# Another order of steps on four engines of a fused attention and MLP kernel

## The edit

The lists of steps of TensorE, VectorE, ScalarE and GpSimd have another order, and some steps work on another tile of the turn: the transposes of x1 and the scores of self attention move to the end of a turn for a tile one younger, the cross scores and the query projection ahead of them move to the next turn. The two halves of the scores stand next to each other on TensorE as before. VectorE's list has five stages, and six turns stand ahead of the loop on every engine. Waits are added where the new order no longer implies them. `norm0` multiplies by the reciprocal sum with a tensor_tensor over a broadcast operand in place of a tensor_scalar.

```diff
--- before.py
+++ after.py
@@ -40,7 +40,7 @@
 FF = 688
 FT = -(-FF // P)
 FC = FF // 2
-STAGES = 4
+FIRST = 6
 TILES = PAIRS + 1
 EPS = 1e-6
 MASKED = -1e30
@@ -240,7 +240,7 @@
             if not (isinstance(v, int) and v <= 0):
                 eng.wait_ge(s, v)
-        def turns(eng, body, first=STAGES, stages=STAGES):
+        def turns(eng, body, stages, first=FIRST):
@@ -337,7 +337,7 @@
                 do(fetch, 0)
                 do(store, 4)
-            turns(sp, body, stages=STAGES + 1)
+            turns(sp, body, 5)
             for p in range(2):
                 sp.wait_ge(h2_stored[p], 16 * (PAIRS // 2))
@@ -427,6 +427,8 @@
                 gp.tensor_copy(scal[p][:, 2:4], mask_tab[:, bass.ds(2 * j, 2)]).then_inc(scal_done, 1)
             def rstd_h1(j, p):
+                for h in range(2):
+                    after(pool, p2_done[h], j - 1)
                 root(ss2, rstd2[p], v2, ss2_done, v2_done, rstd2_done, j + 1)
             def rotate2(j, p):
@@ -460,16 +462,16 @@
                                  ALU.mult).then_inc(kexp2_done, 1)
             def body(do):
-                do(rstd_fused, 1)
+                do(expand_self, 2)
+                do(slot_of, 3)
+                do(rstd_h1, 3)
                 do(rstd_x1, 1)
                 do(expand_cross, 2)
-                do(slot_of, 2)
                 do(rotate2, 1)
-                do(rstd_h1, 2)
                 do(fuse, 0)
-                do(expand_self, 1)
-
-            turns(pool, body)
+                do(rstd_fused, 0)
+
+            turns(pool, body, 4)
             for p in range(2):
@@ -567,36 +569,44 @@
             def x_high(j, p):
                 act.wait_ge(xcT_loaded[p], 8 * (j - p) + 16)
+                after(act, mz_ready, j)
                 sc.activation(xhi[:, :], xcT[p][:, 0:D], ACT.Copy).then_inc(xhi_done, 1)
             def exp0(j, p):
                 act.wait_ge(nmax0_done, j + 1)
+                after(act, p0n_done, j)
                 for b in range(2):
                     r = slice(64 * b, 64 * b + 64)
                     last = sc.activation(p0[r, r], B[0][r, 0:SEQ], ACT.Exp, bias=nmax0[r, :], accum_out=sum0[r, :])
                 last.then_inc(p0_done, 1)
             def context_high(j, p):
+                after(act, mz_ready, j)
                 copy(achi[:, :], B[0][:, SEQ + P:SEQ + 2 * P], acT_ready, j + 1, achi_done)
             def tanh(j, p):
                 act.wait_ge(mz_ready, j + 1)
+                after(act, gmc_done, j)
                 sc.activation(th[:, :], B[2][:, D:2 * D], ACT.Tanh, scale=0.5).then_inc(th_done, 1)
             def square_fused(j, p):
+                after(act, v0_done, j)
                 square(fused, fused_done, j + 1, junk, ss0, ss0_done)
             def square_x1(j, p):
+                after(act, v1_done, j)
                 square(x1[p], x1_done, j + 1, junk, ss1, ss1_done)
             def x1_high(j, p):
+                after(act, qkv_ready[2], j)
                 copy(x1hi[:, :], B[0][:, 0:D], x1T_ready, j + 1, x1hi_done)
             def l_of(c, bank):
                 def step(j, p):
                     act.wait_ge(scal_done, 2 * j + 2)
+                    after(act, (q_evac, k_evac, v_evac)[c], j)
                     act.wait_ge(qkv_ready[c], j + 1)
                     sc.activation(l_part[:, c * D:(c + 1) * D], B[bank][:, D:2 * D], ACT.Copy, scale=scal[p][:, 1:2]).then_inc(lpart_done[c], 1)
                 return step
@@ -604,9 +614,12 @@
             l_of_q, l_of_k, l_of_v = l_of(0, 1), l_of(1, 2), l_of(2, 1)
             def copy_kT(j, p):
+                after(act, kexp_done, j)
                 copy(kT[:, :], B[5][:, D:2 * D], qkT_ready, j + 1, kT_copied)
             def copy_qT(j, p):
+                for h in range(2):
+                    after(act, s_sc[h], j)
                 copy(qself[:, :], B[5][:, 0:D], qkT_ready, j + 1, qT_copied)
             def copy_ckT(j, p):
@@ -618,6 +631,7 @@
                 act.wait_ge(ckv_ready, j + 1)
+                after(act, pv2_ready, 2 * (j - 1))
                 for b in range(2):
                     for r in range(2):
                         last = sc.activation(heads(vbd2[p][b][:, :], CHD + 1)[64 * r:64 * r + 64, :, r, 0:CHD],
@@ -669,39 +683,39 @@
                 sc.activation(mlp_hi[:, bass.ds(j * MLP_PART, MLP_PART)], mlp_raw[p][:, :], ACT.Copy).then_inc(rawhi_done, 1)
             def body(do):
-                do(copy_cv, 2)
-                do(square_fused, 1)
-                do(copy_ckT, 2)
+                do(l_of_v, 2)
+                do(square_h1, 3)
+                do(copy_h1T, 3)
+                do(mlp_high, 0)
+                do(square_x1, 1)
+                do(x_high, 0)
+                do(copy_cqT, 3)
+                do(exp_self(0), 2)
+                do(l_of_k, 1)
+                do(exp_self(1), 2)
+                do(exp0, 0)
+                do(split_qkv(0), 0)
+                do(copy_pT(0), 2)
+                do(l_of_q, 1)
+                do(split_dense, 1)
+                do(copy_pT(1), 2)
                 do(exp_cross(0), 3)
-                do(mlp_high, 0)
-                do(l_of_v, 2)
+                do(context_high, 0)
                 do(exp_cross(1), 3)
                 do(copy_p2T(0), 3)
-                do(x1_high, 1)
-                do(exp_self(0), 2)
-                do(x_high, 0)
                 do(copy_p2T(1), 3)
-                do(exp_self(1), 2)
-                do(copy_pT(0), 2)
-                do(square_x1, 1)
-                do(split_dense, 1)
-                do(copy_pT(1), 2)
-                do(exp0, 0)
-                do(split_qkv(0), 0)
+                do(tanh, 0)
                 do(split_qkv(1), 0)
+                do(att_high, 2)
+                do(square_fused, 0)
+                do(copy_qT, 1)
+                do(copy_kT, 1)
                 do(catt_high, 3)
-                do(l_of_k, 1)
-                do(att_high, 2)
-                do(l_of_q, 1)
-                do(context_high, 0)
-                do(copy_h1T, 2)
-                do(square_h1, 2)
-                do(copy_cqT, 2)
-                do(tanh, 0)
-                do(copy_kT, 1)
-                do(copy_qT, 1)
-
-            turns(act, body)
+                do(copy_ckT, 1)
+                do(copy_cv, 1)
+                do(x1_high, 0)
+
+            turns(act, body, 4)
             def square_row(s, p):
@@ -864,16 +878,19 @@
             def max0(j, p):
                 dve.wait_ge(s0_ready, j + 1)
+                after(dve, p0_done, j)
                 ve.tensor_reduce(nmax0[:, :], B[0][:, 0:SEQ], AX.X, ALU.max, negate=True).then_inc(nmax0_done, 1)
             def norm0(j, p):
                 dve.wait_ge(p0_done, j + 1)
                 ve.reciprocal(rs0[:, :], sum0[:, :]).then_inc(rs0_done, 1)
                 dve.wait_ge(rs0_done, j + 1)
-                ve.tensor_scalar(p0n[:, :], p0[:, :], rs0[:, 0:1], None, ALU.mult).then_inc(p0n_done, 1)
+                after(dve, p0T_ready, j)
+                ve.tensor_tensor(p0n[:, :], p0[:, :], rs0[:, :].to_broadcast([P, P]), ALU.mult).then_inc(p0n_done, 1)
             def copy_p0T(j, p):
                 dve.wait_ge(p0T_ready, j + 1)
+                after(dve, acT_ready, j)
                 ve.tensor_copy(p0T[:, :], B[0][:, SEQ:SEQ + P]).then_inc(p0T_copied, 1)
             def context_low(j, p):
@@ -925,6 +942,7 @@
             def rotate(j, p):
                 dve.wait_ge(rot1_done, j + 1)
                 dve.wait_ge(rot2_done, 2 * j + 2)
+                after(dve, qkT_ready, j)
                 ve.tensor_tensor(qkr[:, :], rot1[:, :], rot2[:, :], ALU.add).then_inc(qkr_done, 1)
             def shift_self(h):
@@ -970,39 +988,39 @@
                 ve.tensor_tensor(mlp_lo[:, part], mlp_raw[p][:, :], mlp_hi[:, part].bitcast(F32), ALU.subtract).then_inc(rawlo_done, 1)
             def body(do):
-                do(shift_cross(1), 3)
+                do(mlp_low, 1)
+                do(add_dense, 3)
                 do(norm_x1, 1)
+                do(catt_low, 4)
+                do(x1_low, 1)
+                do(add_cross, 4)
+                do(add_vv, 2)
                 do(shift_self(0), 2)
-                do(x1_low, 1)
-                do(split_dense, 1)
+                do(scale_xW, 0)
                 do(shift_self(1), 2)
-                do(add_vv, 2)
-                do(divide_cross, 3)
-                do(scale_xW, 0)
                 do(max0, 0)
                 do(read_tables, 0)
                 do(x_low, 0)
+                do(add_vk, 1)
+                do(norm0, 0)
+                do(shift_cross(0), 3)
+                do(copy_p0T, 0)
+                do(shift_cross(1), 3)
+                do(add_vq, 1)
+                do(context_low, 0)
+                do(split_qkv(0), 0)
+                do(rotate1, 1)
                 do(divide_self, 2)
-                do(catt_low, 3)
-                do(norm0, 0)
+                do(rotate, 1)
+                do(gate_context, 0)
```

(72 more changed lines are left out.)

## The program it belongs to

```python
# layer 0
scores = einsum(x, memory @ W_mem) / sqrt(256); attn = softmax(scores)
ctx = attn @ memory_proj
x = rmsnorm(x + sigmoid([x, ctx] @ W_gate + b_gate) * ctx)
# layer 1
mixed = where(vm, rms(x) @ v_qkv, rms(x) @ l_qkv)
q, k, v = rotary(split(mixed)); c = sdpa(q, k, v, causal=True)
x = x + where(vm, c @ v_dense, c @ l_dense)
x = x + sdpa(rms(x) @ cq_w, split(context @ ckv_w), causal=False) @ cdense_w
x = x + where(vm, mlp_v(rms(x)), mlp_l(rms(x)))
```

## Where the time went without the edit

| what | us |
|---|---|
| median of three runs | 935.19 |
| the profiled execution, its time | 934.68 |
| the same, its span | 932.8 |
| TensorE matmul busy | 845.2 (91%) |
| VectorE busy | 626.3 (67%) |
| GpSimd busy | 496.3 (53%) |
| ScalarE busy | 490.1 (53%) |
| subtraction of the maximum, 128x512, mean | 0.700 |
| its reduction, mean | 0.686 |

### Its profile

How to read it: one execution, slowest core, us unless ns; L and a number is a source line. 1 busy time by engine, 2 the same in 40 slices (tenths; PEclk the granted TensorE clock), 3 DMA queues, 4 the chain that set the end, 5 groups by cost and what they waited for, 6 DMA issues and landing times.

```text
span 932.8 us, 22960 instructions
## 1 busy us (share of the span) xinstructions
PE 845.2 (91%) x7263; PEld 699.5 (75%) x7264; DVE 626.3 (67%) x1427; ACT 490.1 (53%) x1429; POOL 496.3 (53%) x1040
## 2 busy tenths in 40 slices
PE   4699999999999999999999999999759999999994
PEld 3477777777776777776777776777449999999994
DVE  4677777777777787877777777777524545554552
ACT  4356556666556665566666566665434434343431
POOL 2345555545555446555455555455335666666662
PEclk9789999999999999999999999999959999999998
DMA  6001111000111000111010110010001111111110
GB/s 210 24 24 30 30 34 52 28 28 28 28 45 41 28 28 28 28 51 34 28 28 28 28 57 28 28 28 7 13 23 30 35 39 39 35 38 39 39 39 17
DMA packets 29497, 33.86 MB, mean 36 GB/s; under 512 B 5440, under 2 KB 26882, under 8 KB 29474
## 3 DMA queue, kind: packets, MB, share of 16 engines
q1 hardware_dynamic: 25250, 25.01, 8.9%
q0 software_dynamic: 4224, 8.56, 3.0%
HBM read 25.14 MB, written 8.55 MB: 36 GB/s over the span
## 4 chain that ended last, share of the span: by engine, by line
PE 70%; DVE 12%; issue 7%; ACT 5%; POOL 4%; DMA 1%; SPq 1%; POOLq 0%; ACTq 0%; DVEq 0%
PE bank L1075 43%; PE bank L1082 9%; DVE vbd L914 4%; PE bank L1221 4%; PE bank L1205 4%; POOL kself L448 3%; PE bank L1269 2%; DVE mx L843 2%; ACT probs2T L561 2%; DVE bank L845 2%; PE bank L1202 2%; DVE x1lo L895 1%; PE bank L1142 1%; PE bank L1059 1%; PE bank L1124 1%
## 5 line engine op out<-in xcount | busy, mean ns | idle before, releaser
L393 POOL TENSOR_TENSOR v<-ss,eps 128x1 f32<-128x1 f32 x129 | 24.2, 187 | 246.9 <-ACT junk L566 241.1
L843 DVE TENSOR_REDUCE mx<-bank 128x8 f32<-128x512 f32 x128 | 87.8, 686 | 28.6 <-PE bank L1269 21.4
L845 DVE TENSOR_TENSOR bank<-bank,mx 128x512 f32<-128x512 f32 x128 | 89.5, 700 | 4.4
L1082 PE MATMUL bank<-cst,probs 128*128 128x128 f32 x512 | 82.0, 284 | 8.3 <-ACT probs L630 5.7
L1075 PE MATMUL bank<-mlp_hi,dense_hi 128*128 x264 | 87.5, 334 | 1.3 <-DVE dense_lo L1019 1.1
L1075 PE MATMUL bank<-qkv_hi,x1hi 128*128 128x512 f32 x192 | 86.8, 452 | 0.0
L1075 PE MATMUL bank<-mlp_lo,dense_hi 128*128 x264 | 84.1, 321 | 0.0
L387 POOL TENSOR_TENSOR tick<-nhalf 1x1 f32<-1x1 f32 x261 | 48.0, 184 | 65.0 <-DVE probs L1025 42.2
L395 POOL TENSOR_TENSOR rstd<-v,nhalf 128x1 f32<-128x1 f32 x129 | 72.2, 560 | 10.1
L1075 PE MATMUL bank<-qkv_lo,x1hi 128*128 128x512 f32 x192 | 77.5, 404 | 0.0
L1082 PEld LDWEIGHTS bank<-cst,probs 128*128 128x128 f32 x512 | 58.0, 143 | 25.8 <-issue 11.9
(11 more groups left out here) (220 smaller groups left out, 2504.0 us busy)
## 6 DMA issues: line engine op xcount, KB each, us to landing
xcT<-in_xcT SPq DMA_DIRECT2D x32, 192.0 KB, 2.4
mlp_raw<-in_mlp_w SPq DMA_DIRECT2D x32, 134.0 KB, 2.4
xin<-in_x SPq DMA_DIRECT2D x32, 128.0 KB, 2.1
h_rows<-h SPq DMA_DIRECT2D x32, 128.0 KB, 2.1
cin<-in_ctx SPq DMA_DIRECT2D x32, 64.0 KB, 2.5
mlp_lo<-in_qkv_w SPq DMA_DIRECT2D x2, 768.0 KB, 7.5
mlp_lo<-in_l_w SPq DMA_DIRECT2D x1, 640.0 KB, 4.6
kself<-h_rows,gi POOLq DMA_INDIRECT x33, 2.9
```

Source lines behind the costliest of these rows:

```text
L843: ve.tensor_reduce(ms, s3, AX.X, ALU.max).then_inc(m_done[h], 1)
L845: ve.tensor_tensor(s3, s3, ms.unsqueeze(2).to_broadcast([P, HH, SEQ]), ALU.subtract).then_inc(done[h], 1)
L1082: last = te.transpose(dst[:, t * P:(t + 1) * P], src[:, t * P:(t + 1) * P], ident)
```

## A guess before measuring

TensorE was taken to set the pace where the change acts; 32 turns times about 0.6 us, less 3 us at the drain, gave 16 us gained and a forecast of 919 us, range 898 to 940.

## On the chip

Run time went down by 1.5%.

The kernel after the change takes 920.61 us (median of four runs, 920.44 to 920.95) against 934.85 us before (932.49 to 935.46): ratio 0.9853, 95% interval 0.9841 to 0.9865. The profiled execution has a span of 918.8 us against 932.8, 14.0 us less. One of the four executions of a later run, the new order with GpSimd's expansions cut to one column, went at a granted clock of 0.84 and took 931.29 us; that run's median is 889.27 us without it and 890.24 with it.

What follows compares the result with a forecast made beforehand.

Steps and rivals of the forecast that it cites:

- TensorE bounds the kernel before: Steady part: TensorE busy 131.48 of 140 us, idle some 1.2 us a turn; a perfect order could give back some 37 us.
- The wait for the expanded keys: TensorE before the self scores, waiting for GpSimd's 1.90 us expansion: 9.2 + 6.7 us should go, about 0.6 us a turn.
- The smaller waits of before: TensorE's remaining small waits: forecast to shrink in part, with no size given.
- The arithmetic on TensorE is unchanged: TensorE does the same arithmetic after the change; no gain or loss was entered for it.
- In-order VectorE gives back 0.2 to 0.4 us a turn: VectorE copies transposed first probabilities between the cross scores' two shifts; that chain may return 0.2 to 0.4 us a turn.
- the wait at the transposes of q and k: TensorE waiting there for VectorE's chain: over 1.7 us a turn would mean about 950 us; slower had chance 0.24.
- The sum: 32 turns times about 0.6 us: Whole kernel: 32 turns times about 0.6 us, less 3 us for the last tiles, gives 16 us gained.
- The normalisation of the first probabilities falls to near 0.29 us: On VectorE, from 0.60 us to near 0.29 us as a tensor_tensor; worth nearly nothing by itself, the engine having slack.
- The last tiles lose 3 us: At the drain, already thin at 24.34 busy of 40 us, the last tiles pass through more of a turn: perhaps 3 us lost.

## Looking back

### Why the prediction was right, and what cancelled in it

The main cause of the outcome, 14.2 us less: the new order takes away TensorE's wait for the expanded keys and puts the halves of the two weighings side by side, and a ring through VectorE gives back a good part of it. The numbers that show it: with the halves put apart again the kernel takes 932.3 us, 11.7 us more, nearly all of the gain; with GpSimd's expansions cut to one column the old order takes 912.72 us, 21.8 us less than before; and with the same cut the new order takes 889.27 us, 31.3 us less than the kernel after, where no step of TensorE had waited for an expansion. These sizes do not add, since each also moves TensorE's waits. Nor does joining the halves pay by itself: in the old order it made the kernel 1.4% slower, 950.8 us.

- *TensorE bounds the kernel before and idles some 1.2 us of a turn of about 20 us.* Right: 1.21 us of 19.86. (A turn is one pass of the software pipeline, one tile.)
- *The wait for the expanded keys, 9.2 + 6.7 us in 500 us, goes, worth about 0.6 us a turn.* Right that it goes: it is not among the waits after the change. The smaller waits of before, 10.5 us in 500 us, are gone too, where they were forecast to shrink in part.
- *The arithmetic on TensorE is unchanged*, which put its busy time into the sum at nothing. This step failed. The two halves stand together as before for the scores, but for the weighings of the values they do so only after the change. The matmuls are the same, yet the weighing fell from 17.95 to 15.68 us in seven turns, 0.32 us a turn, and all of TensorE's busy time from 18.65 to 18.42 us a turn: a stretch of 16 of these small matmuls takes some 0.65 us and one of 32 some 1.1 us, not twice as much. With the halves put apart in the new order a turn took 19.69 us against 19.42, 0.27 of the 0.44 us that the change won.
- *In-order VectorE gives back 0.2 to 0.4 us a turn, by the copy of the transposed probabilities between the two shifts of the cross scores, with the wait at the transposes of q and k.* Right in kind, wrong in place and size. TensorE does not wait at those transposes. It waits 10.2 us for that copy, 9.8 us for the self attention result and 6.6 us for x1 in 500 us, 26.6 us in all, or 1.0 us a turn: as much as all the listed waits that went, 26.4 us. And the copy is late because VectorE is still at work, not because it waits.
- *The sum: 32 turns times about 0.6 us.* It does not follow from its own terms. The 0.6 us is the wait for the keys alone; less the 0.2 to 0.4 us given back it would be 0.2 to 0.4, unless the small waits paid for the return, and they had no price.
- *What the prediction did not see: VectorE gets slower.* In the new order the normalisation of x1 falls beside the expansion of the self keys, that of the first probabilities starts earlier in the cross one, beside which it stood before, and the rotation starts 0.04 us after GpSimd's half in place of 0.06 us before it. They take 1.19, 0.82 and 1.25 us against 0.49, 0.60 and 0.69. With fills that read nothing in place of the expansions, the first two fell to 0.48 and 0.29 us and the kernel to 892.44 us. The rotation stayed at 1.25 us there, and was not tried by itself. "A DVE instruction with two SBUF inputs contends with a GpSimd instruction that reads SBUF, not with one that only writes it" is the rule of the Trainium skill, SBUF — State Buffer, section Who interferes with whom; the traces agree with it: beside fills the two took 0.48 and 0.29 us, beside expansions, which read, 1.19 and 0.82. Which of the two began first mattered as well: in the trace before, VectorE's rotation began at 414.78 us, GpSimd's at 414.84, and VectorE's took 0.69 us.
- *The normalisation of the first probabilities falls to near 0.29 us as a tensor_tensor and, on an engine with slack, is worth nearly nothing.* The worth is right: 918.93 us with the tensor_scalar put back, by its interval not to be told from 920.61. The duration is wrong: 0.82 us, and 0.75 as a tensor_scalar, since both forms are held by GpSimd's expansion. Nor was the form what made it 0.60 us long before: with the expansions cut in the old order the tensor_scalar took 0.29 us. And the slack was gone: VectorE's list is the largest part of the chain in the steady turns after the change. The forecast took 0.29 us from an instruction with an operand in PSUM, which had GpSimd's cross expansion beside it and was not held.
- *The last tiles lose 3 us.* Wrong: the last three follow 8.3 us closer, the first is 6.0 us later, 2.3 us won at the two ends. What made them closer was not tried.

The forecast of 919 us lies 1.6 us from the measured 920.61, by 0.6 us in each of 32 turns less 3 us, where the traces have about 12.5 us in the 28 steady turns, 0.44 us each, 2.3 us more at the two ends and 0.8 us lost in the MLP half, 14.0 us in all. That it lies so close is luck in part: the gain from joining the halves and the larger return through VectorE were both missing from the sum and worked against each other, and so did the turn, too large by 0.16 us, and the ends, wrong in sign.

### What to carry to other kernels

Put short matmuls of one kind next to each other when their inputs can be ready together, and count the stretches as well as the matmuls: with the same matmuls, putting the halves apart cost 11.7 us of 920. Set the order around them along with it: in the old order joining them made the kernel 1.4% slower. Before two-input instructions of VectorE on SBUF are moved, look at what GpSimd reads at that place; an instruction whose duration differs between two orders may hold a wait that the profile calls busy, as these did (0.49 against 1.19 us for the normalisation of x1). When an order removes the largest wait, look for the next ring and not only at the engine that was the limit: VectorE went from 12% to 40% of the chain.

### What the runs showed of the hardware that was not expected

- A held VectorE instruction ends sooner after its release than its own length. The normalisation of the first probabilities ended 0.15 us after GpSimd's expansion and takes 0.29 us when free; the normalisation of x1 0.28 us after, against 0.48 us. Six turns in a row show the same, 0.14 to 0.16 and 0.27 to 0.28 us, but the ends of GpSimd's instructions are rough in a profile.
- Fills of 1024 columns took 0.95 to 0.97 us each on GpSimd and held neither normalisation, where an expansion to 1024 columns took 1.91 us and held both.
- TensorE's busy time is no fixed sum. With GpSimd's expansions cut in the new order no TensorE step changed, and its busy time fell from 18.42 to 18.01 us a turn, beside the 0.58 us less of idle time.
